# Topologies of a graph convolution: two joints per matmul from high and low parts, in three groups

### Which function is being tuned?

```python
def subset(Ai, c1w, c1b, c2w, c2b, c3w, c3b, rw, rb):        # three of them
    inp = _conv1x1(rw, rb, x)                                # 256 -> 256 channels
    x1 = jnp.einsum('rc,ncv->nrv', c1w, xm) + c1b[:, None]   # xm = x.mean(axis=2)
    x2 = jnp.einsum('rc,ncv->nrv', c2w, xm) + c2b[:, None]
    m = jnp.tanh(x1[:, :, :, None] - x2[:, :, None, :])      # 32 x 17 x 17
    Af = jnp.einsum('or,nruv->nouv', c3w, m) + c3b[:, None, None]
    Af = Af * alpha[0] + Ai[None, None]                      # the topologies
    return jnp.einsum('ncuv,nctv->nctu', Af, inp)
y = jax.vmap(subset)(...).sum(0)
y = jax.nn.relu(gbn_s[:, None, None] * y + gbn_b[:, None, None] + x)
# then two temporal convolutions (5 taps), a max pool and a plain branch of y,
# each behind a 1x1 convolution to 64 channels, joined, and relu(out + x)
```

### What does the change do?

The topologies of two neighbouring joints are computed by one product with 116 of the array's columns: the blocks of `tanh` stand 64 columns apart, and both they and `c3` are split into high and low parts, so that each pair takes three matmuls with 256 moving columns. Seventeen joints go in three groups of up to eight (nine pairs, joint 15 computed twice). The two banks `ps_tr` hold one group together; ScalarE takes the rows of the even joints, VectorE those of the odd ones, and of the last pair VectorE alone. The next group waits until both have taken theirs. ScalarE computes tanh once more over all rows in place, and VectorE subtracts to get the low parts. To make room, `y_low` and `h` have one buffer in place of two, and `x_sum` lies inside `pool_in`; waits are added for each of these. Evictions of stage one move from twelve to eight on VectorE. Most slot tables change by some places.

```diff
-UPG = 4
+UPG = 8
 N_TOP = -(-V // UPG)
-TR_S2 = (N_TOP + 1) // 2
-TRB = TR_S2 + NE // 2
+TR_S2 = (0, 1)
+TRB = (NE // 2, 1 + NE // 2)
-TOP_AT = (0, 2, 2, 5, 9)
-TOP_OUT = (1, 2, 2, 5, 9)
+TOP_AT = (1, 3, 8)
+TOP_OUT = (1, 6, 7)
-YL_AT = (32, 36, 36, 38, 41, 45, 45, 49)
+YL_AT = (32, 36, 37, 39, 41, 44, 46, 48)
-HL_AT = (34, 38, 42, 43, 48, 48, 51, 54)
+HL_AT = (37, 39, 40, 48, 51, 51, 52, 63)
-DVE_UNITS = (0, 1, 4, 8, 13, 18, 22, 25, 26, 29, 32, 35)
+DVE_UNITS = (0, 6, 13, 24, 30, 32, 33, 35)
...
-        yl = [sb(f"y_low{i}", [P, CB, YW], F32R) for i in range(2)]
-        hf = [sb(f"h{i}", [P, BR, YW // 2]) for i in range(2)]
+        yl = sb("y_low", [P, CB, YW], F32R)
+        hf = sb("h", [P, BR, YW // 2])
...
-        mbd = sb("tanh_blocks", [KM, V * KC])
-        c3T = sb("c3T", [KM, CB * P])
+        mbh = sb("blocks_high", [KM, V * HB], F32R)
+        mbl = sb("blocks_low", [KM, V * HB], F32R)
+        c3h = sb("c3_high", [KM, CB * P], F32R)
+        c3l = sb("c3_low", [KM, CB * P], F32R)
-        acc = sb("x_sum", [P, CB, ACC])
+        acc = mf[:, V:V + CB * ACC].rearrange("p (c a) -> p c a", c=CB)
...
+        def topology(j, e, cb):
+            pairs = -(-min(UPG, V - j * UPG) // 2)
+            src = ps_tr2[HB * e:HB * e + KC, 0:pairs * CB * P].rearrange("k (r c p) -> k r c p", c=CB, p=P)[:, :, cb, :]
+            first = min(j * UPG, V - 2) + e
+            rows = top[HB * cb:HB * cb + KC, first:first + 2 * pairs - 1, :]
+            return bass.AP(top, rows.offset, [rows.ap[0], [2 * P, pairs], [1, P]]), src
...
             def x_sum(n, h, r, i):
-                    if some(n):
-                        pool.wait_ge(tanh_ready, n)
+                    if some(n - 1):
+                        pool.wait_ge(pool_added, (n - 2) * NW + 1)
...
             def take_top(n, j):
-                us = min(UPG, V - j * UPG)
-                dve.wait_ge(tr_full[j % 2], n * TRB + tr_top(j) + 1)
-                nc.vector.tensor_copy(top[0:KP, j * UPG:j * UPG + us, :],
-                                      ps_tr[j % 2][0:KP, 0:us * P].rearrange("k (u p) -> k u p", p=P)
-                                      ).then_inc(tr_taken[j % 2], 1)
+                dve.wait_ge(top_full, n * N_TOP + j + 1)
+                for cb in range(CB):
+                    dst, src = topology(j, 1, cb)
+                    ins = nc.vector.tensor_copy(dst, src)
+                ins.then_inc(top_taken[1], 1)
...
             def tanh(n):
...
+                    ins = nc.scalar.activation(blocks(mbh, i), of_subset(i), ACT.Tanh,
+                                               bias=der[REL * i:REL * (i + 1), D_D:D_D + 1], scale=1.0 / T)
+                ins.then_inc(tanh_high, 1)
+                act.wait_ge(tanh_high, n + 1)
+                nc.scalar.activation(diff, diff, ACT.Tanh, bias=der[0:SUB * REL, D_D:D_D + 1],
+                                     scale=1.0 / T).then_inc(tanh_full, 1)
...
+            def tanh_low(n):
+                dve.wait_ge(tanh_full, n + 1)
+                for i in range(SUB):
+                    ins = nc.vector.tensor_tensor(blocks(mbl, i), of_subset(i), blocks(mbh, i).bitcast(F32),
+                                                  ALU.subtract)
+                ins.then_inc(tanh_ready, 1)
...
             def hidden_h(m, k):
-                if some(m * NK + k - 1):
-                    act.wait_ge(hl_ready, m * NK + k - 1)
+                if some(m * NK + k):
+                    act.wait_ge(hl_ready, m * NK + k)
...
             def hidden_m(m, k):
+                if k * YW < CB * ACC:
+                    act.wait_ge(tanh_ready, min(m + 2, NS) if isinstance(m, int) else m + 2)
...
             def y_low(m, k):
+                if some(m * NK + k):
+                    dve.wait_ge(m_full, m * NK + k)
...
             def topologies(n, j):
...
-                if some(n * TRB + tr_top(j)):
-                    pe.wait_ge(tr_taken[j % 2], n * TRB + tr_top(j))
-                for uu in range(min(UPG, V - j * UPG)):
-                    u = j * UPG + uu
-                    for c in range(2):
-                        ins = nc.tensor.matmul(ps_tr[j % 2][HB * c:HB * c + KC, uu * P:(uu + 1) * P],
-                                               mbd[:, u * KC:(u + 1) * KC], c3T[:, c * P:(c + 1) * P],
-                                               start=True, stop=True)
-                ins.then_inc(tr_full[j % 2], 1)
+                    pe.wait_ge(tr_taken[1], n * TRB[1] + 1)
+                    if some(n * TRB[0]):
+                        pe.wait_ge(tr_taken[0], n * TRB[0])
+                else:
+                    pe.wait_ge(top_taken[0], n * (V // UPG) + j)
+                    pe.wait_ge(top_taken[1], n * N_TOP + j)
+                for pair in range(-(-min(UPG, V - j * UPG) // 2)):
+                    u = min(j * UPG + 2 * pair, V - 2)
+                    cols = slice(u * HB, u * HB + KP)
+                    ins = three(ps_tr2[0:KP, pair * CB * P:(pair + 1) * CB * P], (mbh[:, cols], mbl[:, cols]),
+                                (c3h[:, :], c3l[:, :]), True, True)
+                ins.then_inc(top_full, 1)
```

More of the change, by code:

```diff
@@ L78 @@
[L78 to L82, removed]
-HL_AT = (34, 38, 42, 43, 48, 48, 51, 54)
-CV0_AT = (45, 49, 58)
[L85 to L94, removed]
@@ L95 @@
-XSUM_AT = (14, 17, 23, 24, 24, 25, 27)
-READ_AT = (4, 4, 4, 12, 13, 17, 17, 21)
+TR_S2 = (0, 1)
+TRB = (NE // 2, 1 + NE // 2)
+TOP_AT = (1, 3, 8)
+TOP_OUT = (1, 6, 7)
+S2_AT = (11, 12, 14, 15, 19, 19, 21, 26)
+S2_OUT = (12, 12, 16, 17, 19, 20, 26, 26)
+PROJ_AT = 28
+TANH_AT = 29
+TLOW_AT = 31
+MEAN_AT = 25
+YR = 3 * QW + V
+YTR_AT = (28, 29, 33, 37, 37, 40, 42, 46)
+ADD_AT = (28, 33, 33, 37, 38, 41, 43, 46)
+YH_AT = (30, 35, 35, 38, 40, 43, 45, 48)
+YL_AT = (32, 36, 37, 39, 41, 44, 46, 48)
+S3H_AT = (34, 37, 39, 40, 43, 47, 48, 50)
@@ new lines @@
+H_AT = (34, 37, 39, 41, 44, 47, 49, 51)
+S3M_AT = (35, 37, 39, 41, 43, 47, 49, 51)
+M_AT = (36, 37, 40, 41, 45, 46, 49, 51)
+HH_AT = (35, 37, 39, 41, 45, 46, 49, 55)
+PL_AT = (36, 37, 38, 41, 43, 45, 52, 54)
+HL_AT = (37, 39, 40, 48, 51, 51, 52, 63)
+CV0_AT = (45, 49, 58)
+CV1_AT = (41, 51, 59)
+CA0_AT = (43, 51, 57)
+CA1_AT = (42, 53, 59)
+OUTA_AT = (45, 53, 61)
+POOL_AT = (40, 50, 53)
+OUTB_AT = (45, 50, 56)
+STORE_AT = (47, 54, 57)
+LOAD_AT = (17, 18, 24)
+XH_AT = (31, 0, 6, 14, 19, 23)
+XL_AT = (35, 3, 9, 16, 29, 33)
@@ L99, in at @@
+XSUM_AT = (14, 18, 23, 24, 24, 26, 30)
+READ_AT = (1, 1, 5, 11, 13, 17, 17, 18)
 def at(slots, q):
     return [i for i, s in enumerate(slots) if s == q]
-DVE_UNITS = (0, 1, 4, 8, 13, 18, 22, 25, 26, 29, 32, 35)
+DVE_UNITS = (0, 6, 13, 24, 30, 32, 33, 35)
 ACT_UNITS = [q for q in range(NU) if q not in DVE_UNITS]
@@ L165, in build @@
         der = sb("derived", [P, ND])
-        acc = sb("x_sum", [P, CB, ACC])
+        acc = mf[:, V:V + CB * ACC].rearrange("p (c a) -> p c a", c=CB)
         xm = sb("xm", [P, CB, V])
         proj2 = sb("proj2", [SUB * REL, V])
-        diff = acc[:, :, :].rearrange("p c a -> p (c a)")[0:SUB * REL, 0:V * V]
+        diff = mf[0:SUB * REL, V:V + V * V]
         ps_s = [bank(f"ps_inp{i}") for i in range(2)]
-        ps_tr = [bank(f"ps_tr{i}") for i in range(2)]
+        ps_tr2 = ctx.enter_context(nc.psum_tensor("ps_tr", [P, 2 * 512], F32))
+        ps_tr = [ps_tr2[:, i * 512:(i + 1) * 512] for i in range(2)]
         ps_h = bank("ps_h")
@@ L183, in build @@
         st_rows = room[:, 3072:3072 + NR]
+        st_c3 = room[0:KM, 3840:3840 + CB * P]
+        st_mb = room[SUB * REL:KM, 4096:4096 + V * KC]
         rw_loaded = sem("rw_loaded")
         consts_loaded = sem("consts_loaded")
-        blocks_cleared = sem("blocks_cleared")
         fill_set = sem("fill_set")
@@ L204, in build @@
         tr_taken = [sem(f"tr_taken{i}") for i in range(2)]
+        top_full = sem("top_full")
+        top_taken = [sem(f"top_taken{i}") for i in range(2)]
         odd_full = [sem(f"odd_full{i}") for i in range(2)]
@@ L209, in build @@
         proj2_ready = sem("proj2_ready")
+        tanh_high = sem("tanh_high")
+        tanh_full = sem("tanh_full")
         tanh_ready = sem("tanh_ready")
@@ L257, in eighth, with blocks, of_subset @@
             return h * NE + (NE * r + e) // RING, (NE * r + e) % RING
+        def blocks(buf, i):
+            rows = buf[REL * i:REL * (i + 1), :]
+            return bass.AP(buf, rows.offset + i, [rows.ap[0], [HB, V], [SUB, V]])
+        def of_subset(i):
+            return diff[REL * i:REL * (i + 1), :].rearrange("r (u v) -> r u v", v=V)
+        def topology(j, e, cb):
[4 more added lines that the diff above has]
+            return bass.AP(top, rows.offset, [rows.ap[0], [2 * P, pairs], [1, P]]), src
         def odd_before(q):
@@ L327, in read_inp @@
                 elif m >= 0:
-                    sp.wait_ge(tr_full[1], m * TRB + TR_S2 + old // 2 + 1)
+                    sp.wait_ge(tr_full[1], m * TRB[1] + TR_S2[1] + old // 2 + 1)
                 slot = eighth(h, r, e)[1]
@@ L365, in _ @@
```

(61 more changed lines are left out.)

21 lines of the change are left out of this document (5 added, 16 removed).

### What does the profiler show before the change?

How to read it: one execution, slowest core, us unless ns; L and a number is a source line. 1 busy time by engine, 2 the same in 40 slices (tenths; PEclk the granted TensorE clock), 3 DMA queues, 4 the chain that set the end, 5 groups by cost and what they waited for, 6 DMA issues and landing times.

```text
span 3668.4 us, 108780 instructions
## 1 busy us (share of the span) xinstructions
PE 3537.8 (96%) x45792; PEld 3272.1 (89%) x45792; DVE 2742.0 (75%) x4591; ACT 2533.8 (69%) x4705; POOL 1345.0 (37%) x1012
## 2 busy tenths in 40 slices
PE   5999999999999999999999999999999999999996
PEld 5898998999999998999989999999899998999985
DVE  4677876777777777777778777777677777877787
ACT  3667776777767776777677767777677767776764
POOL 2343334333343334333433334333433343334331
PEclk9999999999999999999999999999999999999997
DMA  7888888888888888788888888788878888888873
GB/s 245 257 277 255 258 272 276 250 256 263 283 257 253 268 280 268 250 262 275 278 251 260 266 272 267 245 267 284 258 248 264 272 280 251 260 269 280 262 232 107
DMA packets 928530, 951.67 MB, mean 259 GB/s; under 512 B 20294, under 2 KB 657195, under 8 KB 928048
## 3 DMA queue, kind: packets, MB, share of 16 engines
q1 hardware_dynamic: 928048, 944.72, 82.0%
HBM read 511.71 MB, written 432.93 MB: 258 GB/s over the span
## 4 chain that ended last, share of the span: by engine, by line
PE 85%; DVE 10%; issue 2%; DMA 1%; SPq 1%; ACT 1%; POOL 0%; DVEq 0%; POOLq 0%; ACTq 0%
PE ps_inp L773 15%; PE ps_inp L775 13%; PE ps_inp L774 13%; PE ps_tr L831 5%; PE ps_tr L809 5%; PE ps_c L831 4%; PE ps_c L773 4%; PE ps_c L774 4%; PE ps_c L775 4%; PE ps_h L773 3%; PE ps_m L773 3%; PE ps_h L775 2%; PE ps_m L775 2%; PE ps_h L774 2%; PE ps_m L774 2%; DVE inp L647 2%
## 5 line engine op out<-in xcount | busy, mean ns | idle before, releaser
L773 PE MATMUL ps_inp<-x_high,rw_high 128*128 128x384 f32 (+1 forms) x3456 | 1176.3, 340 | 42.4 <-POOL x_low L398 33.3
L454 ACT ACTIVATE inp<-ps_inp,derived 128x384 f32<-128x384 f32 (+1 forms) x1152 | 643.6, 564 | 751.3 <-PE ps_inp L775 745.0
L775 PE MATMUL ps_inp<-x_high,rw_low 128*128 128x384 f32 (+1 forms) x3456 | 1135.3, 328 | 0.0
L774 PE MATMUL ps_inp<-x_low,rw_high 128*128 128x384 f32 (+1 forms) x3456 | 1134.1, 328 | 0.3 <-issue 0.3
L398 POOL TENSOR_TENSOR x_low<-x,x_high 128x768 fp32r<-128x768 f32 (+1 forms) x288 | 645.5, 2241 | 791.2 <-ACT x_high L445 791.2
L416 POOL TENSOR_TENSOR h_low<-h,h_high 128x272 fp32r<-128x272 f32 x384 | 258.2, 672 | 1508.1 <-DVE h_high L697 1508.1
L773 PEld LDWEIGHTS ps_inp<-x_high,rw_high 128*128 128x128 f32 x3456 | 651.7, 189 | 120.9 <-issue 74.4
L774 PEld LDWEIGHTS ps_inp<-x_low,rw_high 128*128 128x128 f32 x3456 | 653.5, 189 | 4.4 <-issue 4.4
L775 PEld LDWEIGHTS ps_inp<-x_high,rw_low 128*128 128x128 f32 x3456 | 651.6, 189 | 0.1
L502 ACT ACTIVATE h<-ps_h,derived 64x136 f32<-64x136 f32 x1536 | 565.0, 368 | 117.0 <-PE ps_h L775 102.3
L647 DVE TENSOR_SCALAR inp<-ps_inp,derived 128x384 f32<-128x384 f32 (+1 forms) x576 | 336.3, 584 | 347.1 <-PE ps_inp L775 334.4
(11 more groups left out here) (66 smaller groups left out, 5806.9 us busy)
## 6 DMA issues: line engine op xcount, KB each, us to landing
inpT<-inp_by_row SPq DMA_DIRECT2D x384, 1024.0 KB, 9.1
inp_by_row<-inp SPq DMA_DIRECT2D x480, 576.0 KB, 5.6
x<-in_x SPq DMA_DIRECT2D x96, 748.0 KB, 8.2
out<-x SPq DMA_DIRECT2D x96, 748.0 KB, 5.5
inp_by_row<-inp SPq DMA_DIRECT2D x96, 384.0 KB, 3.9
x<-in_x SPq DMA_DIRECT2D x48, 680.0 KB, 4.7
out<-x SPq DMA_DIRECT2D x48, 680.0 KB, 3.8
inp_by_row<-yT SPq DMA_DIRECT2D x6, 832.0 KB, 8.3
```

What stands on the lines that cost most here:

```text
L454: nc.scalar.activation(staged(k, b), ps_s[q % 2][:, 0:vs * T].rearrange("c (v t) -> c v t", t=T), ACT.Identity, bias=der[:, D_IN + b:D_IN ...
L773: nc.tensor.matmul(out, w[0], a[0], start=first, stop=False)
L774: nc.tensor.matmul(out, w[0], a[1], start=False, stop=False)
L775: return nc.tensor.matmul(out, w[1], a[0], start=False, stop=last)
```

### How long did it take before?

| what | value |
|---|---|
| median of 3 executions | 3679.21 us (3679.1 to 3685.78) |
| the profiled execution's own time | 3670.18 us |
| its span in the profile | 3668.4 us |
| TensorE matmul, busy | 3537.8 us (96%) |
| VectorE, busy | 2742.0 us (75%) |
| ScalarE, busy | 2533.8 us (69%) |
| GpSimd, busy | 1345.0 us (37%) |
| busy share of DMA queue 1 | 82.0% |
| chain that ended last | PE 85%, DVE 10%, issue 2%, DMA 1%, SyncE queue 1%, ACT 1% |

### What was expected?

TensorE was taken as the bound: topologies at 3.2 us instead of 4.7 gain 1.5 us a sample, 72 us in 48 samples; less 24 us for VectorE's full head and buffer waits, 48 us, giving 3631 us, between 3596 and 3676.

### What happened to the run time?

The kernel now needs 5.9% more time.

The changed kernel takes 3898.78 us (median of four, 3894.76 to 3899.05) against 3682.2 us for the kernel before in the same comparison: 1.059 times as long, 95% interval 1.0575 to 1.0606. It is 217 us slower, 4.5 us a sample.

The account below looks back on a forecast made before the run.

Parts of the forecast that it names:

- what bounds it: Over about one sample, TensorE bounds the kernel: it works 73.39 us of a 75 us stretch, at full clock.
- the price of TensorE's matmuls: Topologies at a sample's head: 68 old records take about 4.7 us, 27 new matmuls 3.2 us; TensorE gains 1.5 us.
- the 72 us: TensorE's gain from the new topologies, 1.5 us a sample over 48 samples, the most the change can give.
- the price of the copies: Evictions of topologies by halves: near 0.9 us more on ScalarE and 1.8 us more on VectorE.
- hands four evictions of stage one to ScalarE, so its sum hardly moves: VectorE: four evictions given to ScalarE offset its added copies and subtraction; its sum hardly moves, its head stays full.
- I expect a third of the gain to be lost there: 72 less 24: Full VectorE at the head and single-buffer waits cost 24 of 72 us, leaving 48 us, 1 us a sample.
- The rival: VectorE sets the head; later y_low makes TensorE wait about 2 us more a sample, near 3705 us; slower: 0.15.

### Why was the prediction wrong?

**The main cause.** The kernel before owed its 3679 us to its order of slots and its split of stage one's evictions. The new structure can't run well in that order, and the order that it has instead costs more than its shorter matmuls save: the kernel before with nothing changed but its slot tables and that split took 3941.77 us (ratio 1.0723, 1.0706 to 1.0741), 263 us more, with the same list of TensorE's waits as the changed kernel. With all of the old tables and the old split put back, the changed kernel took 4199 us, and with second buffers for y_low and h besides (the low part left out of the products to make room) still 3901. Inside the new order the new topologies gain. With two buffers and without the second tanh and its subtraction the changed kernel took 3851 us, 91 us under 3942; working out the low part adds 30 and the single buffers add 18. So 3679 + 263 - 91 + 30 + 18 = 3899, the measured time, as it must be, since each term is the difference of two runs.

The same runs can be walked the other way: the new topologies in the old order add 222 us with two buffers, the single buffers add 298, and then the new order takes off 300. So 263 us is the price of the new order beside the old topologies, not in every kernel, and what is shown is that no order tried serves the new structure as the old order served the old one. Which slots cost the 263 us, and what share the split of evictions has, was not taken apart. No order made for the new topologies with two buffers was tried. The place of `x_sum` inside `pool_in` was kept in every run of the new topologies; the waits added for it end none of GpSimd's or ScalarE's waits in the changed kernel's trace, but it was not tested by itself.

**Right: what bounds it, and the price of TensorE's matmuls.** The prediction took TensorE for the bound, and put 27 matmuls with 256 columns at 3.2 us a sample against 4.7 for the old ones. The changed kernel shows twelve in 1.41 us, 3.2 us for 27. It called the 72 us that follow the most that the change can give, but its range began at 3596 us, 83 us down. In the new order the trade was worth 91 us (two buffers, no low part), 19 above that most; in the old order the same trade with the low part worked out lost 222. So the gain in matmuls is only one part of either difference.

**Right: the price of the copies.** They were put at 0.9 us more a sample on ScalarE and 1.8 on VectorE. ScalarE's went from 56.1 + 12.9 to 112.5 us (0.9 a sample), VectorE's from 65.3 to 133.3 + 28.3 (2.0). The low part was put at 1.3 us on VectorE and measured 79.4 us, 1.7 a sample. ScalarE's other new work was left without a price: its sum rose by 179 us, 100 of them from four more evictions a sample and 26 from the second tanh. TensorE's waits for ScalarE's evictions rose from 3.5 to 49.7 us.

**Wrong: "hands four evictions of stage one to ScalarE, so its sum hardly moves".** VectorE's sum rose by 218 us, 4.5 a sample. The evictions did bring it down by 107 us (336.3 to 229.4), the copies (96) and the low part (79) ate that, and 137 us came from the last pool window, whose three steps went from 0.85, 0.86 and 0.92 us to 1.81, 1.84 and 1.83 because the new slots lay them on GpSimd's sums. With the old tables of the loads, sums and graph products in the changed kernel the steps were back at 0.86 to 0.92 us, yet that kernel took 4024 us. The collision is real; what it is worth by itself no run shows, as that one moved other pieces too. With the old split of evictions alone in the changed kernel TensorE waited 204.8 us for VectorE's evictions and the time was 4148 us.

**The step that failed: "I expect a third of the gain to be lost there: 72 less 24".** The prediction charged the change with a full VectorE at the head and with waits of single buffers, guessed at 24 us, and gave the slot tables no term at all. Laid on the kernel before, the new tables and the new split cost 263 us, more than the whole loss. The single buffers cost 18 us in the new order, so the 24 us were near by luck: in the old order, in which the prediction had read its rows, they cost 298. The rows that it rested on said enough to be wary: VectorE worked 13.67 of 14 us at a sample's head, beside 13.55 on TensorE. Where two engines are full together, a gain on one is only had in an order in which the other is never late, and a table entry that moves a bank's reader can become a wait of TensorE. One entry can be seen in the trace: the addition of the plain branch moved from slot 36 to 37, behind the transposes of two chunks (2.5 us) in place of one, and TensorE waits 1.4 us for it at the head (61.8 us in all, 1.5 before). With the old tables of the y stage this wait was gone (0.2 us), but the kernel took 4324 us: one wait removed is not its time won.

**The rival** had VectorE at the head and later y_low's, 2 us a sample and 3705 us. The side was right. The wait for y_low grew only from 26.9 to 47.1 us, though, and two buffers did not touch it (47.9 us); with the old topologies, two buffers and the new order it was 49.6. So it is the order, not the held-back y_low. TensorE's idle time grew by 207 us over several waits, 4.3 a sample, twice what the rival had.

**What the waits set off.** The clock was granted low for 55 us of the span before and for 123 us after, by the clock records of the two traces (its mean over the span was 0.993 and 0.984). The windows of the changed kernel around one of TensorE's stops in the graph product (columns: stretch, us, busy time of each engine, clock, DMA share, GB/s):

```profile
1536.00:1541.40 5.40, 2.52 (x106) 1.80 (x104) 4.78 (x5) 3.39 (x5) 2.99 (x3) 1.00 1.04 334
...
1542.40:1545.60 3.20, 3.20 (x11) 3.20 (x12) 0.69 (x1) 1.00 (x3) 2.73 (x2) 0.52 0.99 358
1545.60:1550.00 4.40, 4.40 (x84) 3.95 (x83) 0.12 (x1) 1.88 (x4) 0.00 (x0) 1.00 0.34 74
```

TensorE worked 2.52 of 5.4 us, and the clock then stood at 0.52 of full speed, the lower of its two levels (1.2 GHz), for 3.2 us. At half speed the 68 us more are an estimate of at most 34 us of time. The Trainium skill, "TensorE: Matmul & The Clock Gate", section "What's actually happening", names the same two levels and idle time as what leads to the lower; the trace agrees with this row.

The stop itself has no releaser in the trace ("issue", 50.0 us in 25 stops, up to 3.8; 12.5 before). In the middle of the span such a stop comes about every 236 us, that is every three samples, one pass of the program's loop. In the kernel before with the new tables these stops are as large (48.4 us), and in the changed structure with two buffers and the old tables they are not (15.1). So they belong to the new order; what feeds them was not tested.

### What carries over to other kernels?

Where one engine is the bound and a second is full beside it, price the order before the arithmetic: list each bank and buffer whose reader moves, and what now stands ahead of that reader on its own queue. A table of slots tuned for one structure is part of that structure; lay the new order on the old kernel as a separate run before crediting or blaming the new work. Buffers given up for room have no price of their own: here they were worth 298 us in one order and 18 in another.

### What was not expected of the hardware?

VectorE and GpSimd held each other up. The same pool step over 680 columns took 0.85 us alone and 1.81 us beside GpSimd's sums, and two of the five sums took 1.86 us against 1.36. The trace reads like turns: the sum that began at 1769.45 ended at 1771.31, the pool step that began at 1770.12 ended at 1772.03, 0.72 us after it, and the next sum, begun at 1771.39, took 1.86 us again. A cast with one input did no better: in the kernel before with the new tables, beside x_low on GpSimd,

```profile
1750.82 2.64 POOL L398 TENSOR_TENSOR x_low<-x,x_high 128x768 fp32r<-128x768 f32 x1 [4.90 <-ACT x_high L445]
...
1751.30 2.33 DVE L697 CAST h_high<-h 128x272 fp32r<-128x272 f32 x1
```

it took 2.33 us where its mean before was 0.31. It ended 0.17 us after GpSimd's instruction, and this came once in nearly every sample, 46 times. The Trainium skill, "GPSIMD Engine Reference", section "1. Specifications", has the two engines share their interfaces to SBUF, with contention for VectorE instructions with two SBUF inputs or in a 2-port mode. The trace agrees for the pool's steps, which have two such inputs each; in which mode the cast ran, no run here shows.
